# Thirteen blocks of source rows fetched row by row by SyncE and ScalarE, addressed in bytes

## What was changed

13 blocks are spare in place of 4: blocks 29, 60, ..., 401, one in 31. The rows of a spare block are cut into 32 parts of 32 rows. SyncE fetches 19 of the parts, at most 20 rows for each block that passes; ScalarE fetches the other 13, 14 rows behind the two GELUs of each block. Node numbers are turned into byte addresses once, by one multiplication on VectorE, and each engine loads 32 addresses from SBUF at once where SyncE loaded 8 node numbers. The wide path of VectorE, which these data do not take, is unrolled.

```diff
-PERIOD = 5 * G_RING + 1
-SPARES = NB // PERIOD
+PERIOD = 31
+SPARE_AT = PERIOD - 2
+SPARES = len(range(SPARE_AT, NB, PERIOD))
 SPARE_BUFS = 2
-SPARE_ROWS = 14
+LOADED = 32
+PARTS = BLOCK // LOADED
+Q = LOADED // TILES
+SP_PARTS = 19
+SP_ROWS = 20
+ACT_ROWS = 14
+ROW_BYTES = 4 * D
...
-            return s % PERIOD == PERIOD - 1 and s // PERIOD < SPARES
+            return s % PERIOD == SPARE_AT
...
+        h_bytes = h_dram.rearrange("n d -> (n d)").bitcast(mybir.dt.uint8)
+        spare_bytes = spare[:, :, :, :].bitcast(mybir.dt.uint8)
...
-            def spare_part(k, p):
-
-                if p == 0 and k >= SPARE_BUFS:
-                    sp.wait_ge(msg_done, (k - SPARE_BUFS + 1) * PERIOD)
-                _, nodes = nc.values_load_multi_w_load_instructions(
-                    spare_idx[p:p + 1, k, :], engines=(mybir.EngineType.SP,), min_val=0, max_val=N - 1,
...
-                for t in range(TILES):
-                    sp.dma_start(spare[p:p + 1, k % SPARE_BUFS, t, :], h_dram[bass.ds(nodes[t], 1), :]
-                                 ).then_inc(spare_in[k], 16)
-
-            parts = [(k, p) for k in range(SPARES) for p in range(P)]
+            def spare_part(k, q):
+
+                if q == 0 and k >= SPARE_BUFS:
+                    sp.wait_ge(msg_done, (k - SPARE_BUFS) * PERIOD + SPARE_AT + 1)
+                _, at = nc.values_load_multi_w_load_instructions(
+                    spare_idx[q:q + 1, k, :], engines=(mybir.EngineType.SP,),
+                    min_val=0, max_val=(N - 1) * ROW_BYTES,
...
+                for r in range(LOADED):
+                    p, t = q * Q + r // TILES, r % TILES
+                    sp.dma_start(spare_bytes[p:p + 1, k % SPARE_BUFS, t, :],
+                                 h_bytes[bass.ds(at[r], ROW_BYTES)].unsqueeze(0)).then_inc(spare_in[k], 16)
+
+            parts = [(k, q) for k in range(SPARES) for q in range(SP_PARTS)]
...
-                while spare_done[0] < len(parts) and (spare_done[0] + 1) * TILES <= (b + 1) * SPARE_ROWS:
+                while parts_done[0] < len(parts) and (parts_done[0] + 1) * LOADED <= (b + 2) * SP_ROWS:
...
+            rows_ahead = [(k, q, r) for k in range(SPARES) for q in range(SP_PARTS, PARTS) for r in range(LOADED)]
+            at = []
+
+            def spare_rows(first_row):
+
+                for k, q, r in rows_ahead[first_row:first_row + ACT_ROWS]:
+                    if r == 0:
+                        if q == SP_PARTS and k >= SPARE_BUFS:
+                            act.wait_ge(msg_done, (k - SPARE_BUFS) * PERIOD + SPARE_AT + 1)
+                        _, at[:] = nc.values_load_multi_w_load_instructions(
+                            spare_idx[q:q + 1, k, :], engines=(mybir.EngineType.Activation,),
...
+                    p, t = q * Q + r // TILES, r % TILES
+                    act.dma_start(spare_bytes[p:p + 1, k % SPARE_BUFS, t, :],
+                                  h_bytes[bass.ds(at[r], ROW_BYTES)].unsqueeze(0)).then_inc(spare_in[k], 16)
+
             for b in range(2, NB):
                 gelu_second(b, b)
                 if b + 2 < NB:
                     gelu_first(b + 2, b + 2)
+                spare_rows((b - 2) * ACT_ROWS)
...
+            dve.wait_ge(spare_idx_in, 16 * SPARES)
+            dve.tensor_scalar(spare_idx[:, :, :], spare_idx[:, :, :], ROW_BYTES, None, ALU.mult
+                              ).then_inc(spare_at_ready, 1)
```

More of the change, by code:

```diff
@@ L133, in edge_gated_layer @@
         spare = sb("spare", [P, SPARE_BUFS, TILES, D])
-        spare_idx = sb("spare_idx", [P, SPARES, TILES], I32)
+        spare_idx = sb("spare_idx", [PARTS, SPARES, LOADED], I32)
         rows_i = rows[:, G_RING // 2:G_RING, :, :].rearrange("p (c k) t d -> p c (k t d)", c=CHUNKS
@@ L189, in edge_gated_layer @@
         spare_idx_in = sem("spare_idx_in")
+        spare_at_ready = sem("spare_at_ready")
         spare_in = [sem(f"spare_in{k}") for k in range(SPARES)]
@@ L242, in is_spare @@
         def is_spare(s):
-            return s % PERIOD == PERIOD - 1 and s // PERIOD < SPARES
+            return s % PERIOD == SPARE_AT
         def place(b):
-            return b - min(b // PERIOD, SPARES)
+            return b - (b + PERIOD - 1 - SPARE_AT) // PERIOD
+        h_bytes = h_dram.rearrange("n d -> (n d)").bitcast(mybir.dt.uint8)
+        spare_bytes = spare[:, :, :, :].bitcast(mybir.dt.uint8)
         def tiles_of(b):
@@ L293, in _ @@
                          ).then_inc(x_late_in, 16)
+            for k in range(SPARES):
+                sp.dma_start(spare_idx[:, k, :],
+                             src[k * PERIOD + SPARE_AT, :, :].rearrange("(q r) t -> q (r t)", r=Q)
+                             ).then_inc(spare_idx_in, 16)
             sp.wait_ge(bounds_step, 1 + 2 * CHUNKS)
@@ L301, in _ @@
             sp.dma_start(top[:, :], bounds_dram[1:2, 0:NB]).then_inc(base_in, 16)
[L303 to L306, removed]
+            sp.wait_ge(spare_at_ready, 1)
             sp.wait_ge(h_out, 32 * LN_STEPS)
-            def spare_part(k, p):
-                if p == 0 and k >= SPARE_BUFS:
-                    sp.wait_ge(msg_done, (k - SPARE_BUFS + 1) * PERIOD)
-                _, nodes = nc.values_load_multi_w_load_instructions(
-                    spare_idx[p:p + 1, k, :], engines=(mybir.EngineType.SP,), min_val=0, max_val=N - 1,
-                    skip_runtime_bounds_check_because="a source is a node, and the DMA checks its bounds")
-                for t in range(TILES):
-                    sp.dma_start(spare[p:p + 1, k % SPARE_BUFS, t, :], h_dram[bass.ds(nodes[t], 1), :]
-                                 ).then_inc(spare_in[k], 16)
@@ L320, in _ @@
-            parts = [(k, p) for k in range(SPARES) for p in range(P)]
-            spare_done = [0]
+            def spare_part(k, q):
[4 more added lines that the diff above has]
+                    min_val=0, max_val=(N - 1) * ROW_BYTES,
+                    skip_runtime_bounds_check_because="a source is a node, and the DMA checks its bounds")
+                for r in range(LOADED):
+                    p, t = q * Q + r // TILES, r % TILES
+                    sp.dma_start(spare_bytes[p:p + 1, k % SPARE_BUFS, t, :],
+                                 h_bytes[bass.ds(at[r], ROW_BYTES)].unsqueeze(0)).then_inc(spare_in[k], 16)
@@ L323, in spare_rows @@
+            parts = [(k, q) for k in range(SPARES) for q in range(SP_PARTS)]
+            parts_done = [0]
             def spare_rows(b):
-                while spare_done[0] < len(parts) and (spare_done[0] + 1) * TILES <= (b + 1) * SPARE_ROWS:
-                    spare_part(*parts[spare_done[0]])
-                    spare_done[0] += 1
+                while parts_done[0] < len(parts) and (parts_done[0] + 1) * LOADED <= (b + 2) * SP_ROWS:
+                    spare_part(*parts[parts_done[0]])
+                    parts_done[0] += 1
@@ L482, in _ @@
             act.wait_ge(w_last_ready, 7)
+            act.wait_ge(spare_at_ready, 1)
+            act.wait_ge(h_out, 32 * LN_STEPS)
+            rows_ahead = [(k, q, r) for k in range(SPARES) for q in range(SP_PARTS, PARTS) for r in range(LOADED)]
[7 more added lines that the diff above has]
+                            spare_idx[q:q + 1, k, :], engines=(mybir.EngineType.Activation,),
+                            min_val=0, max_val=(N - 1) * ROW_BYTES,
+                            skip_runtime_bounds_check_because="a source is a node, and the DMA checks its bounds")
+                    p, t = q * Q + r // TILES, r % TILES
+                    act.dma_start(spare_bytes[p:p + 1, k % SPARE_BUFS, t, :],
+                                  h_bytes[bass.ds(at[r], ROW_BYTES)].unsqueeze(0)).then_inc(spare_in[k], 16)
             for b in range(2, NB):
@@ L741, in message @@
                     slot = place(s) % G_RING
-                    used = uses(b - min(s // PERIOD, SPARES), G_RING) - 1
+                    used = uses(place(b), G_RING) - 1
                     dve.wait_ge(gathered[slot], used * 16 * TILES + 16 * n)
@@ L936, in _ @@
                 wide(0, 0)
[L937 to L941, removed]
+                for b in range(1, NB):
+                    wide(b, b)
                 dve.sem_inc(acc_done, 1)
```

## The program it belongs to

```python
h = jnp.maximum(_layernorm(x), 0.0)                 # 12500 x 64
h0 = edge_attr_32 @ W0 + b0                          # per edge, 32 -> 64
t = gelu(h0) @ W1 + b1
t = gelu(t) @ W2 + b2
score = (h0 + t) @ W3 + b3                           # per edge, 64
msg = h[src] * score                                 # a row of h for each edge
sums = segment_sum(msg, dst); cnt = segment_sum(1, dst)
out = x + (sums / maximum(cnt, 1)) @ Wo + bo
```

## Where the time went without the edit

| | before |
|---|---|
| median of 3 runs | 4005.4 us (4004.75 to 4005.69) |
| the profiled execution: its own time, its span | 4005.05 us, 4003.3 us |
| PE (TensorE) busy | 3243.6 us, 81% |
| POOL (GpSimd) busy | 3015.2 us, 75% |
| DVE (VectorE) busy | 1084.3 us, 27% |
| ACT (ScalarE) busy | 584.7 us, 15% |
| GpSimd's indirect DMAs from `h` | 3143 |
| row fetches issued by SyncE | 4096, 0.2 KB each |
| mean granted TensorE clock | 0.791 of full speed |

### One profiled run, no edit

One profiled execution on the slowest core, in us unless ns is written; L12 is line 12 of the kernel. 1 busy time (PEld: TensorE's weight loads), 2 busy tenths in 40 slices (PEclk: granted clock), 3 DMA queues, 4 the chain that ended last, 5 costly groups with the idle time before them and its releaser, 6 DMA issues.

```text
span 4003.3 us, 47545 instructions
## 1 busy us (share of the span) xinstructions
PE 3243.6 (81%) x12308; PEld 2133.8 (53%) x12309; DVE 1084.3 (27%) x2563; ACT 584.7 (15%) x838; POOL 3015.2 (75%) x3196
## 2 busy tenths in 40 slices
PE   4988888888878888888888888888788888888879
PEld 2655555555555555555555555555555555555557
DVE  7322222222222222222222222222222222222234
ACT  4111111111111111111111111111111111111111
POOL 7777777777777777777777777777777777777776
PEclk8987777787787777777777777777777787777777
DMA  5121111111111111111111111111111111111112
GB/s 143 43 45 45 38 41 43 40 41 41 40 41 41 41 41 41 43 40 41 41 41 40 40 41 41 41 41 41 40 40 40 40 42 40 40 40 40 40 37 60
DMA packets 225168, 175.55 MB, mean 44 GB/s; under 512 B 120316, under 2 KB 172029, under 8 KB 224616
## 3 DMA queue, kind: packets, MB, share of 16 engines
q0 software_dynamic: 102112, 104.77, 12.7%
q1 hardware_dynamic: 122256, 65.99, 6.3%
q10 hardware_dynamic: 616, 3.20, 0.2%
HBM read 167.30 MB, written 6.40 MB: 43 GB/s over the span
## 4 chain that ended last, share of the span: by engine, by line
POOL 73%; issue 24%; PE 2%; POOLq 0%; DVE 0%; DMA 0%; DVEq 0%
POOL rows L377 73%; PE ps_h1a L586 0%; PE ps_h1b L586 0%; PE ps_wb L544 0%; PE ps_wa L544 0%; PE ps_h1a L518 0%; POOLq L400 0%; PE ps_sb L529 0%; PE ps_sa L529 0%; PE ps_sa L524 0%; PE ps_sb L524 0%; PE ps_sa L533 0%; PE ps_sb L533 0%; PE ps_h0a L510 0%; PE ps_h1b L518 0%
## 5 line engine op out<-in xcount | busy, mean ns | idle before, releaser
L377 POOL DMA_INDIRECT rows<-h_rows,idx x3143 | 2969.4, 945 | 958.1 <-issue 957.5
L544 PE MATMUL ps_wb<-ln_sq,msg 128*128 128x128 f32 x1608 | 317.4, 359 | 514.6 <-DVE msg L745 514.6
L544 PEld LDWEIGHTS ps_wb<-ln_sq,msg 128*128 128x128 f32 x1608 | 276.4, 256 | 581.2 <-issue 438.6
L745 DVE TENSOR_TENSOR msg<-ps_sa,rows 128x512 f32<-128x512 f32 x200 | 138.3, 692 | 1365.8 <-DMA rows<-h_rows,idx 1350.2
L745 DVE TENSOR_TENSOR msg<-ps_sb,rows 128x512 f32<-128x512 f32 x199 | 137.7, 692 | 1358.8 <-DMA rows<-h_rows,idx 1338.3
L443 ACT ACTIVATE g<-ps_h1b,wp 128x512 f32<-128x512 f32 x201 | 138.1, 687 | 2018.5 <-PE ps_h1b L518 2018.5
L529 PE MATMUL ps_sb<-w_attr,attr 128*128 128x256 f32 x804 | 368.7, 606 | 0.0
L529 PEld LDWEIGHTS ps_sb<-w_attr,attr 128*128 128x128 f32 x804 | 210.5, 289 | 291.1 <-issue 261.5
L544 PE MATMUL ps_wa<-ln_sq,msg 128*128 128x128 f32 x1616 | 241.3, 296 | 151.8 <-DVE msg L745 151.8
L524 PE MATMUL ps_sb<-b_last,wp 1*128 1x512 f32 x402 | 362.0, 995 | 0.0
L533 PEld LDWEIGHTS ps_sb<-w_gelu,g 128*128 128x128 f32 x1608 | 344.2, 296 | 29.6
(11 more groups left out here) (96 smaller groups left out, 2463.5 us busy)
## 6 DMA issues: line engine op xcount, KB each, us to landing
spare<-h_rows SPq DMA_DIRECT2D x4096, 0.2 KB
attr<-in_edges SPq DMA_DIRECT2D x402, 128.0 KB
rows<-h_rows,idx POOLq DMA_INDIRECT x3143, 2.4
xs<-in_x SPq DMA_DIRECT2D x4, 700.0 KB
h_rows<-ln_d ACTq DMA_DIRECT2D x4, 700.0 KB
dst_i<-in_dst SPq DMA_DIRECT2D x1, 1612.0 KB, 25.4
idx<-in_src SPq DMA_DIRECT2D x50, 32.0 KB
rows<-in_dst_rows SPq DMA_DIRECT2D x4, 384.0 KB
```

The lines of the kernel that those rows point to most:

```text
L377: pool.indirect_dma_start(rows[:, slot, t, :], None, table, bass.IndirectOffsetOnAxis(ap=idx[:, part, at, t:t + 1], axis=0),).then_inc(gat ...
L544: pe.matmul(window[0:m * D, 0:m * WIN], msg[:, s % 2, t:t + m, :].rearrange("p t d -> p (t d)"), hot[:, k, t:t + m, :].rearrange("p t n -> ...
L745: dve.tensor_tensor(msg[:, s % 2, 0:n, :], ps_s[s % 2][:, 0:n * D].rearrange("p (t d) -> p t d", d=D), near, ALU.mult).then_inc(msg_done, 1)
```

## Expected

GpSimd's gathers were taken to set the end, if SyncE and ScalarE keep up; 8 blocks off its path save 80 us, 4005 - 80 = 3925 us. Predicted 3926 us, range 3912 to 3990.

## Timing with the edit

The edit saved 2.0% of the run time.

The changed kernel takes 3927.17 us (median of 8 runs, 3926.11 to 3927.44) against 4005.21 us before (8 runs): 78.0 us less, ratio 0.9804 with a 95% interval of 0.9794 to 0.9815. The fall is clear of noise; whether it is more or less than 2% the interval leaves open.

What follows compares the result with a forecast made beforehand.

Steps and rivals of the forecast that it cites:

- GpSimd is the limit, at 10.0 us a block: GpSimd's gathers and the gaps behind them set the end: 1.25 us each with its gap, 10.0 us a block of eight.
- Only 8 of the 9 blocks more count: Ahead of the early projection lie 12 spare blocks instead of 4; block 401 helps only GpSimd: 80 us of 90.
- The row fetches are hidden if a row falls from 0.41 us to about 0.33: On SyncE, byte addresses drop arithmetic from each row; at 0.33 us a row it keeps up with a block in 9.7 us.
- The sum for SyncE: SyncE's rows, address loads, other loads and waits: 9.4 us a block at 0.33 us a row, 10.9 at the old price.
- the way to slower: Rows stay at 0.41 us, load at 3.2: SyncE feeds edge features late, about 4400 us; chance of slower in all 0.18.
- A load of 32 addresses: SyncE's address load, priced as four old ones, 3.2 us, or 1.9 us a block; it may cost less.
- The size: Whole kernel: 80 us less for 8 blocks, 4005 to 3925 us.
- the ring of 16: Spare block buffering: the first spare block's last rows come from ScalarE a block or two late, which the ring absorbs.
- A denser TensorE should speed up: TensorE, 86% busy at clock 0.76, has room; never idle, it got full clock and 104 matmuls in 20 us against 65.

## Review

### Why the prediction was right

The main cause: GpSimd spends 1.25 us on each tile of 128 rows, 10.0 us a block, and sets the end up to the early projection behind block 391 (TensorE multiplies most of the summed messages by the output weights there). The change puts 12 spare blocks ahead of it instead of 4, which takes 8 blocks off GpSimd's path. With one spare block more ahead of the projection and the same 13 in all the kernel took 3916.75 us; with the one behind it given back to GpSimd it took 3926.63 us, against 3927.17 us as changed and 4005.21 us before.

1. *GpSimd is the limit, at 10.0 us a block.* Right. In the kernel with 12 spare blocks, all ahead of the projection, the last gather ahead of the projection starts 78.6 us earlier than before, 9.8 us for each of 8 blocks. (It is the 3,048th, the last of block 392 and not of block 391; neither is spare, so the count of blocks stays.)
2. *Only 8 of the 9 blocks more count; the last one helps only GpSimd.* Right, and the step that a simple count of gathers (90 us, 3915 us) gets wrong. From the start of the projection on TensorE hardly pauses (3.2, 1.5 and 1.3 us, before as after). From the last gather ahead of it to the end of the span it is 113 to 114 us in the four kernels traced for this (before, as changed, and the two with the 13th spare block given back or moved), whatever GpSimd does meanwhile.
3. *The row fetches are hidden if a row falls from 0.41 us to about 0.33.* Right. It fell to 0.32 us, up to 0.34 over pieces of 32 rows. No row of the kernel before gave the 0.33: its trace has a register instruction of 37 ns for each row, and the 0.09 us that went hold more than that, so the size of this term was in part luck. With one bulk DMA of other rows for each spare block in place of all 13,312 fetches the kernel took 3925.42 us, so they cost 1.75 us. The Trainium skill, page "DMA: Bandwidth & Descriptors" ("Rules for kernel authors"), advises coalescing many small transfers because below 64 KB one pays mostly overhead. These transfers are 256 B each; the overhead is there, 0.32 us of the issuing engine for a row, but it lies on engines off the critical path, and the measurement decides.
4. *The sum for SyncE was 9.4 us a block of 9.7; the way to slower was the old price of a row, 10.9 us a block and about 4400 us.* Right in kind, too dear in size. A load of 32 addresses was put at 3.2 us and measures 2.3 us. Between 1000 and 3000 us SyncE waits 1.0 us a block, so it needs 8.7 us. With node numbers in place of byte addresses the kernel took 4306.89 us, and SyncE needed 10.5 us a block between 1000 and 3000 us. The 4400 us forecast for that case are nearer to the measured time than this price is to the measured one, because two errors partly cancel: the price was too high, and 403 times it leaves out the 76 us ahead of the first row and the output at the end.
5. *The size.* 80 us were forecast, 78.0 came. The row fetches' 1.75 us account for most of the difference. In the profiled execution of the changed kernel each gather had a median of 947 ns against 944 before, and its last gather ahead of the projection starts at 3819.1 us, 7.9 us later than with the 13th spare block given back. This is why that execution is 7.5 us longer than the median. The kernel with all 13 spare blocks ahead of the projection has the same 13,312 row fetches and 944 ns, so the 3 ns aren't the fetches' doing; what they came from was not settled.
6. *ScalarE's last rows of the first spare block come a block or two late, and the ring of 16 absorbs it.* Right in effect, wrong about the engine. VectorE's waits of the changed kernel from 250 to 450 us, then the last rows of that block by SyncE (608 up to 338.6 us) and by ScalarE (416 up to 313.6 us):

```profile
DVE msg L780 <- DMA spare<-h_rows: 32.6, 1, 32.6
```

```profile
L332 SPq DMA_DIRECT2D spare<-h_rows x608: 224/227/418, 76.3 to 338.6; - x152
L514 ACTq DMA_DIRECT2D spare<-h_rows x416: 234/235/646, 84.1 to 313.6; - x139
```

The message of the first spare block waited 32.6 us, over three blocks, until 340.0 us, and it was SyncE's rows that came last. GpSimd waited for nobody, and nothing of it reached the end.

7. *A denser TensorE should speed up.* Not borne out, and not needed. From 1000 to 2000 us it was busy 817 us for 3086 matmuls against 815 us for 3036, at a granted clock of 0.79 both times; it had the room without a higher clock. With addresses loaded 8 at a time it waited 960 us for features, was less busy than in these two, and had a higher clock:

```profile
1000.00:2000.00 1000.00, 721.44 (x3138) 488.32 (x3136) 257.88 (x630) 138.81 (x210) 755.59 (x802) 0.83 0.20 42
```

With rows addressed by node number it was less busy still, 1358 us of the 2000 from 1000 us on, at 0.79. In the projection it never idles and has the lower level, 0.50. The windows behind the projection, on which the prediction rested this step, show the full clock without showing that the density brings it.

### What to carry to other kernels

Work taken off the limiting engine counts only up to the point where another engine takes the path over: place it ahead of that point, not evenly. One spare block moved across it was worth 10.4 us; the one behind it was worth nothing. Before handing small jobs to an idle engine, price one of them in the trace with its address arithmetic, multiply by their number in one period of the limit and compare with that period; 0.09 us a row decided here between 3927 and 4307 us.

### What the runs showed of the hardware that was not expected

- A row fetch at an address from a register costs SyncE 0.32 us when the register holds the byte address and 0.41 us when it holds a row number (0.34 and 0.42 in pieces of 32 rows), although the DMA instruction itself takes 225 ns in both.
- A load of values from SBUF into SyncE's registers takes 0.80 us for 8 and 2.31 us for 32: most of it goes with the number of values.
- The chain of waits can go over to another engine for half of the span (SyncE, 53%, with addresses loaded 8 at a time) while the time stays within 0.4 us. Both times it left GpSimd, an update by TensorE fell by chance into an ordinary gap of 0.30 us. Before a share of the chain is believed, look at the gaps of the engine that it leaves: GpSimd had none over 0.3 us for a message or a score in that run, and 362 us of waits for messages in the run with rows addressed by node number.
- TensorE, busy for the whole of a window of 20 us in both, was granted the full clock behind the projection (1.00) and half of it in the projection (0.50).
